# A graph attention layer with residual and layer norm: the turn and the product of the score spread in different steps, three loads a step earlier, and the last batch's residual add on VectorE

## The chip, the core and the metric

The kernel runs on one core of one Trainium2 chip. The metric is device microseconds of one execution, lower is better. Engines are called by the profile's names: PE is TensorE, DVE is VectorE, ACT is ScalarE, POOL is GpSimd, SP is the engine that issues the DMAs.

## What is computed

Eight graphs (batches) of 2048 nodes with 512 features. The weights are shared.

```python
Wh  = x @ W                                   # (8, 2048, 512)
s_i = Wh @ a1;  s_j = Wh @ a2                 # one number per node each
e   = leaky(s_i[:, :, None] + s_j[:, None, :])        # leaky: 0.2 on the negative side
e   = where(adj > 0, e, -9e15)
attention = softmax(e, axis=1)                # over i, for each column j
h   = leaky(einsum('bij,bjf->bif', attention, Wh))
out = layernorm(x + h)                        # over the 512 features, eps 1e-5
```

## The kernel before

**Tiles and steps.** The nodes of a batch are 16 tiles of 128. A tile of columns j gives a 128 x 2048 score: `rectify` (ACT, L517) forms leaky(s_i + s_j), `mask_score` (DVE, L890) adds the turned mask and takes the maximum, `exponential` (ACT, L525 and L529), `split_prob` (ACT, L541) and `low_prob` (DVE, L901) give the probabilities as two float16 halves. `split_x`, `low_x`, the DMA transpose `turn_x`, `project` (PE, L691, 12 matmuls), `split_value` and `low_value` give the values of a tile as two halves. PE sums four tiles of j (a group) into a row tile of the output with 12 matmuls (`rows`, L712 to L714), `keep_first` (ACT) or `add_rows` (DVE, L951) takes the bank into `acc`. There are four banks `main0` to `main3`.

Every engine has its own program, written as one loop over steps `step(b, l)`. In a step PE forms four row tiles (k = 0 to 3) with `project` between k = 1 and k = 2, and the other engines work on tiles that PE needs some steps later: the score of tile l + 5 and the projection of tile l + 4. A step number l runs from 4 to 19 for batch b, and steps 16 to 19 are already the first four of the next batch on PE. The engines are bound only by semaphores, so they can be ahead of each other or behind. All order is written out by hand: what stands earlier in an engine's step is waited for first.

**The next batch's s_i.** The scores of batch b + 1 need s_i of all its nodes, spread over all 128 partitions. It is made beside the steps of batch b. SP loads the 16 tiles of x into a ring of four (`load_stat`, L287) in the step ahead of their use. DVE forms their two dot products (`sum_tile`, L805) and ACT their absolute sums (L478), at the steps of `SUMS`: tiles 0 to 2 in step 4, 3 to 5 in step 5, 6 to 8 in step 6, 9 to 11 in step 7, 12 to 15 in step 8. Each four of them are spread together, at the steps of `SPREADS` (6, 7, 8, 9, numbered 0 to 3): POOL splits s_i into three bfloat16 parts (`parts`, L406 and L410), PE turns these into rows (`turn_parts`, L669, into the bank `aux`), DVE multiplies by a pattern (`part_rows`, L845), PE spreads by a product with ones (`spread_sums`, L674, into `aux` again), ACT copies `aux` to `si_next` (`take_spread`, L498). `SPREADS` 10 is the same for the largest absolute sum. `switch` (DVE, L879) copies `si_next` to `si`, and the first `rectify` of the next batch follows it.

**The end of a batch.** In steps 12 to 19, in groups of two or three row tiles: ACT scales (`scale_rows`, L572), POOL adds x (L422), DVE takes mean and variance, POOL forms the two coefficients, ACT normalises (L579), SP stores (L360). The last batch has a loop of its own over its row tiles, one by one: DVE L951, ACT L572, POOL L450 (the add of x), DVE L1033 and L1036 (statistics), POOL L457, L458, L460, L462 (coefficients), ACT L655 (normalise), SP L373 (store of two tiles).

Of the kernel before, what the change touches and what calls it, by code (L numbers as in the profile page):

```python
# [5 lines left out]
def graph_attention_resnorm(nc, x, adj, w, a, out):  # L6
# [51 lines left out]
    with ctx:  # L58
# [139 lines left out]
        rstd_part = sem("rstd_part")  # L198
        pow_done = sem("pow_done")
        last_pow = sem("last_pow")  # L200
        rstd_done = sem("rstd_done")
        norm_done = sem("norm_done")
        sums_vec = sem("sums_vec")
# [68 lines left out]
        def _(sp):  # L272
# [40 lines left out]
            def step(b, l):  # L313
                if real(b, l, CAST - 1):
                    turn_mask(b, l)
                if real(b, l, CAST + 1):

                    pb_, pt = place(b, l + CAST + 1)
                    for c in range(CS):
                        k = CS * pt + c  # L320
                        r, ck = pt // PAIR, CS * (pt % PAIR) + c
                        wait(sp, cast_done, pb_, CS * STEPS, k - RING + 1)
                        sp.dma_start(
                            adj_sb[:, k % RING, :, :],
                            adj_rows[pb_, :, CR * ck:CR * ck + CR, r * PAIR * P:(r + 1) * PAIR * P],
                        ).then_inc(adj_in[k % RING], 16)
                if real(b, l, TURN):

                    pb_, pt = place(b, l + TURN)
                    wait(sp, xlo_done, pb_, STEPS, pt - 1)  # L330
                    sp.dma_start(x_sb[:, pt % 2, :], x_rows[pb_, pt, :, :]).then_inc(x_in[pt % 2], 16)
                if follows(b):

                    for t in (SUMS[FIRST] if l == FIRST else ()) + SUMS.get(l + 1, ()):
                        load_stat(b + 1, t)
                e = ends(b, l, 0)
                if e is not None:
                    for t in ENDS[e]:
# [27 lines left out]
            for t in range(STEPS + RING):  # L366
                if t < STEPS:
                    load_resid(B - 1, t)
                if t >= RING and t % 2:

                    n = t - RING - 1
                    wait(sp, norm_done, B - 1, STEPS, n + 2)
                    sp.dma_start(out_rows[B - 1, :, n:n + 2, :], acc[:, n:n + 2, :]).then_inc(last_stored, 16)  # L373
            for e in range(len(ENDS)):
                sp.wait_ge(stored[e], 16 * (B - 1) + LEAD[stored[e].name])
            sp.wait_ge(last_stored, 16 * STEPS // 2)


        @block.gpsimd
        def _(pool):  # L380
# [60 lines left out]
            pool.wait_ge(whi_done, 1)  # L441
            nc.gpsimd.tensor_tensor(w_lo[:, :, :], w_scaled, w_hi[:, :, :], ALU.subtract).then_inc(wlo_done, 1)
            run(pool, step)
            for t in range(STEPS + 2):
                if 1 <= t <= STEPS:

                    n = t - 1
                    wait(pool, hleaky_done, B - 1, STEPS, n + 1)
                    wait(pool, xres_in[n % RING], B - 1, 16 * STEPS // RING, 16 * (n // RING + 1))
                    nc.gpsimd.tensor_tensor(acc[:, n, :], acc[:, n, :], x_ring[:, n % RING, :], ALU.add).then_inc(resid_done, 1)  # L450
                if t >= 2:

                    n, q = t - 2, t % 2
                    wait(pool, last_bn, 0, 0, n + 1)
                    wait(pool, norm_done, B - 1, STEPS, n - 1)
                    wait(pool, last_rstd, 0, 0, n)
                    nc.gpsimd.tensor_scalar(vareps[:, q:q + 1], mv[:, q, 1:2], EPS, None, ALU.add).then_inc(last_vareps, 1)  # L457
                    nc.gpsimd.tensor_scalar(less[:, q:q + 1], mv[:, q, 0:1], -1.0, None, ALU.mult).then_inc(last_vareps, 1)  # L458
                    wait(pool, last_vareps, 0, 0, 2 * n + 2)
                    nc.gpsimd.tensor_tensor(rstd[:, q, 0:1], vareps[:, q:q + 1], half[:, 0:1], ALU.pow).then_inc(last_pow, 1)  # L460
                    wait(pool, last_pow, 0, 0, n + 1)
                    nc.gpsimd.tensor_tensor(offset[:, q, 0:1], less[:, q:q + 1], rstd[:, q, 0:1], ALU.mult).then_inc(last_rstd, 1)  # L462


        @block.scalar
        def _(act):
# [115 lines left out]
            def step(b, l):  # L582
# [10 lines left out]
                    for k in range(IT):  # L593
                        keep_first(0, k)
                rows(l - 1, IT - 1)
                if spreads(b, l - 1) in range(GROUPS):
                    take_spread(b + 1, SPREADS[l - 1])
                soon = b < 0 and l < STEPS
                if real(b, l, SCORE) and soon:
                    split_x(b, l)  # L600
                if real(b, l, SCORE):
                    exponential(b, l)
                    if not soon:
                        split_x(b, l)
                pb_, pt = place(b, l + RECT)
                if upfront(pb_, pt + GT - 1) and not first_group(pb_, pt + GT - 1):

# [37 lines left out]
            rectify(0, 2)  # L645
            rectify(0, 3)
            run(act, step)
            for t in range(STEPS + 3):
                if t < STEPS:
                    scale_rows(B - 1, t)  # L650
                if t >= 3:

                    n = t - 3
# [6 lines left out]
        def _(pe):  # L660
# [68 lines left out]
            def step(b, l):  # L729
# [7 lines left out]
                for k in range(IT):  # L737
                    if makes:
                        rows(mb, ml, k)
                    if k == 0 and spreads(b, l) in range(GROUPS):  # L740
                        turn_parts(b + 1, SPREADS[l])
                    if k == 1 and real(b, l, SPLIT):
                        project(b, l)
                if b < 0 and l == STEPS - TURN:

                    pe.wait_ge(wtop_part, 3)
                    spread_max(0)
                if spreads(b, l) is not None:

                    if SPREADS[l] == GROUPS:  # L750
                        wait(pe, spread_read, b + 1, GROUPS + 1, GROUPS)
                        spread_max(b + 1)
                    else:
                        spread_sums(b + 1, SPREADS[l])


            lead(pe, main_done, parts_turned)
# [17 lines left out]
        def _(dve):  # L775
# [190 lines left out]
            def step(b, l):  # L966
# [13 lines left out]
                if b < 0 and l == STEPS - SCORE:  # L980
                    scales(0)
                rows(l - 1, IT - 1)
                if l == STEPS - RECT and follows(b):
                    switch(b + 1)
                if l == STEPS - SCORE and not (b < 0):
                    take_unscale(b)
                if spreads(b, l - 1) == GROUPS:
# [34 lines left out]
            run(dve, step)  # L1022

            add_rows(B - 1, END0 - 1, IT - 1)
            for t in range(STEPS + 2):
                if t < STEPS:
                    add_rows(B - 1, END0 + t // IT, t % IT)
                if t >= 2:

                    n = t - 2  # L1030
                    wait(dve, resid_done, B - 1, STEPS, n + 1)
                    wait(dve, last_bn, 0, 0, n - 1)
                    nc.vector.bn_stats(bn[:, n % 2, :], acc[:, n, :]).then_inc(bn_part, 1)  # L1033
                    wait(dve, bn_part, B - 1, STEPS, n + 1)
                    wait(dve, last_vareps, 0, 0, 2 * n - 2)
                    nc.vector.bn_aggr(mv[:, n % 2, :], bn[:, n % 2, :]).then_inc(last_bn, 1)  # L1036


# [21 lines left out]
```

## Time and profile before

| | us |
|---|---|
| median of 3 runs (lowest, highest) | 1797.19 (1796.57, 1800.47) |
| the profiled execution, its own time | 1797.01 |
| its span | 1795.2 |
| PE busy | 1701.2 (95%) |
| DVE busy | 1508.0 (84%) |
| ACT busy | 1268.1 (71%) |
| POOL busy | 545.9 (30%) |

The time of the profiled execution is 1.8 us more than its span, and 0.2 us under the median. Busy time of PE counts overlapping matmuls once. Work of four engines overlaps all the time, so what a piece costs is read from what waits for it, not from its own length.

### The profile page before, as it was taken

How to read it: one execution, taken by the hardware profiler on the slowest of the kernel's cores; microseconds unless marked ns; L12 is line 12 of the kernel's file. 1: busy time of each engine (PE TensorE's matmuls, PEld its weight loads, DVE VectorE, ACT ScalarE, POOL GpSimd, SP SyncE). 2: the span in 40 equal slices, each digit the busy share in tenths (PEclk: the TensorE clock that was granted, in tenths of full speed). 3: DMA queues.
4: the chain of work that ended last, by engine and by line, in shares of the span. 5: the costliest groups of instructions: out<-in, count | busy, mean ns of one | idle time of the engine just before them, and what ended most of it. 6: DMA issues, size and time to landing. Idle time of an engine off the chain costs nothing.

```text
span 1795.2 us, 24109 instructions
## 1 busy us (share of the span) xinstructions
PE 1701.2 (95%) x7766; PEld 758.0 (42%) x7766; DVE 1508.0 (84%) x2309; ACT 1268.1 (71%) x1595; POOL 545.9 (30%) x517
## 2 busy tenths in 40 slices
PE   2499999999999999999999999999999999999996
PEld 0144444444444444443444444444444444444443
DVE  8879979699897988979798897979979798896744
ACT  4787668866697757967679665886668866697524
POOL 3001107321272104712046120651117320271007
PEclk9999999999999999999999999999999999999998
DMA  6997778887698777998679877798778886698324
GB/s 196 268 237 211 184 204 216 255 216 183 188 257 245 207 174 197 263 226 214 172 215 259 225 205 179 218 254 226 178 204 224 248 214 173 193 257 225 85 47 153
DMA packets 613806, 372.30 MB, mean 207 GB/s; under 512 B 416432, under 2 KB 547504, under 8 KB 613680
## 3 DMA queue, kind: packets, MB, share of 16 engines
q1 hardware_dynamic: 613680, 370.76, 77.3%
q8 instruction: 62, 1.02, 0.2%
q14 instruction: 64, 0.52, 0.1%
HBM read 236.45 MB, written 33.55 MB: 150 GB/s over the span
## 4 chain that ended last, share of the span: by engine, by line
PE 60%; DVE 13%; issue 9%; DMA 7%; ACT 6%; SPq 3%; POOL 2%; DVEq 0%; ACTq 0%; POOLq 0%
PE main L712 15%; PE main L713 15%; PE main L714 15%; PE proj L691 13%; DMA xt<-x_parts 3%; DVE prob_lo L901 2%; ACT acc L579 2%; DVE acc L951 2%; DVE junk_d L805 2%; DMA x_ring<-in_x 2%; DVE score L890 1%; POOL part_of L406 1%; DMA out_y<-acc 1%; SPq L308 1%; DVE mask L930 1%
## 5 line engine op out<-in xcount | busy, mean ns | idle before, releaser
L712 PE MATMUL main<-val_hi,prob_hi 128*128 128x512 f16 x2032 | 772.8, 380 | 0.1
L713 PE MATMUL main<-val_lo,prob_hi 128*128 128x512 f16 x2032 | 771.8, 380 | 0.0
L714 PE MATMUL main<-val_hi,prob_lo 128*128 128x512 f16 x2032 | 771.7, 380 | 0.0
L691 PE MATMUL proj<-w_hi,xt 128*128 128x512 f16 x1024 | 326.7, 380 | 20.1 <-DMA xt<-x_parts 20.1
L901 DVE TENSOR_TENSOR prob_lo<-score,prob_hi 128x2048 f16<-128x2048 f32 x124 | 283.6, 2287 | 52.5 <-ACT prob_hi L541 52.5
L951 DVE TENSOR_TENSOR acc<-main,acc 128x512 f32<-128x512 f32 x384 | 261.0, 680 | 72.3 <-PE main L714 71.9
L712 PEld LDWEIGHTS main<-val_hi,prob_hi 128*128 128x128 f16 x2032 | 199.0, 98 | 242.6 <-issue 8.8
L714 PEld LDWEIGHTS main<-val_hi,prob_lo 128*128 128x128 f16 x2032 | 199.2, 98 | 241.2 <-issue 2.5
L713 PEld LDWEIGHTS main<-val_lo,prob_hi 128*128 128x128 f16 x2032 | 199.2, 98 | 233.1 <-issue 1.7
L890 DVE CUSTOM_DVE_ANT_0 score<-mask_t,score 128x2048 f32<-128x2048 bf16 x124 | 286.3, 2309 | 0.3 <-issue 0.3
L541 ACT ACTIVATE prob_hi<-score 128x2048 f16<-128x2048 f32 x124 | 235.9, 1902 | 68.2 <-PE main L714 68.2
L422 POOL TENSOR_TENSOR acc<-acc,x_ring 128x512 f32<-128x512 f32 x112 | 177.3, 1607 | 326.8 <-ACT acc L572 326.8
L517 ACT ACTIVATE score<-si,s 128x2048 f32<-128x2048 f32 x124 | 246.7, 1990 | 12.1 <-DVE prob_lo L901 12.1
L529 ACT ACTIVATE score<-score,negm 128x2048 f32<-128x2048 f32 x124 | 248.4, 2003 | 4.2
L930 DVE TENSOR_SCALAR mask<-adj_sb 128x1024 bf16<-128x1024 int32 x256 | 209.9, 821 | 0.0
L691 PE MATMUL proj<-w_lo,xt 128*128 128x512 f16 x512 | 194.6, 380 | 0.0
L406 POOL CAST part_of<-s 128x4 bf16<-128x4 f32 x28 | 24.4, 872 | 547.1 <-DVE s_next L805 547.1
L915 DVE SCALAR_TENSOR_TENSOR val_lo<-proj,inv,val_hi 128x512 f16<-128x512 f32 x128 | 95.4, 745 | 96.4 <-ACT val_hi L548 96.4
L691 PEld LDWEIGHTS proj<-w_hi,xt 128*128 128x128 f16 x1024 | 100.4, 98 | 146.8 <-DMA xt<-x_parts 26.9
L548 ACT ACTIVATE val_hi<-proj,inv 128x512 f16<-128x512 f32 x128 | 87.2, 681 | 102.0 <-PE proj L691 101.9
L525 ACT ACTIVATE negm<-peak 128x1 f32<-128x1 f32 x128 | 25.6, 200 | 189.1 <-DVE peak L890 189.0
L428 POOL TENSOR_SCALAR vareps<-mv 128x3 f32<-128x3 f32 (+1 forms) x42 | 90.0, 2142 | 210.2 <-DVE mv L963 199.7
(98 smaller groups left out, 1390.8 us busy)
## 6 DMA issues: line engine op xcount, KB each, us to landing
adj_sb<-in_adj SPq DMA_DIRECT2D x256, 512.0 KB, 4.7
x_ring<-in_x SPq DMA_DIRECT2D x240, 256.0 KB, 5.2
x_sb<-in_x SPq DMA_DIRECT2D x128, 256.0 KB, 5.3
out_y<-acc SPq DMA_DIRECT2D x28, 768.0 KB, 3.9
out_y<-acc SPq DMA_DIRECT2D x22, 512.0 KB, 3.0
prob_hi<-in_x SPq DMA_DIRECT2D x4, 1024.0 KB, 10.7
mask_t<-mask SPq DMA_TRANSPOSE x256, 3.3
xt<-x_parts SPq DMA_TRANSPOSE x128, 3.8
```

The lines of the kernel that those rows point to most:

```text
L422: nc.gpsimd.tensor_tensor(acc[:, t, :], acc[:, t, :], x_ring[:, t % RING, :], ALU.add).then_inc(resid_done, 1)
L517: nc.scalar.activation(score_of(b, t), si[:, :], ACT.Prelu, bias=s2[:, t:t + 1], alpha=ALPHA).then_inc(rect_done, 1)
L529: nc.scalar.activation(score_of(pb_, pt), score_of(pb_, pt), ACT.Exp, bias=negm[:, q:q + 1], accum_out=colsum[:, q:q + 1]).then_inc(exp_do ...
L541: nc.scalar.activation(prob_hi[:, pt % (2 * GT), :], score_of(pb_, pt), ACT.Copy).then_inc(phi_done, 1)
L691: last = nc.tensor.matmul(proj[:, :], xt[:, pt % 2, side, k * P:(k + 1) * P], r_[:, k, :], start=(k == 0 and n == 0), stop=(k == KT - 1 an ...
L712: nc.tensor.matmul(main[k][:, :], ph, val_hi[:, first + j, :], start=(j == 0), stop=False)
L713: nc.tensor.matmul(main[k][:, :], ph, val_lo[:, first + j, :], start=False, stop=False)
L714: last = nc.tensor.matmul(main[k][:, :], pl, val_hi[:, first + j, :], start=False, stop=(j == GT - 1))
L890: nc.vector.tensor_tensor_reduce(out=score_of(pb_, pt), in0=mask_t[:, pt % MT, :], in1=score_of(pb_, pt), scale=1.0, scalar=-3.0e38, op0=A ...
L901: nc.vector.tensor_tensor(prob_lo[:, pt % (2 * GT), :], score_of(pb_, pt), prob_hi[:, pt % (2 * GT), :], ALU.subtract).then_inc(plo_done, 1)
L930: nc.vector.tensor_scalar(mask[:, pt % 2, :, CR * c:CR * c + CR, :].rearrange("p j i q -> p i j q"), adj_sb[:, k % RING, :, :].rearrange(" ...
L951: nc.vector.tensor_tensor(acc[:, it, :], main[k][:, :], acc[:, it, :], ALU.add).then_inc(freed_vec, 1)
```

## The change

Three parts.

1. `turn_parts` on PE stands at the end of its step (behind row tile k = 3) where it stood behind k = 0. `part_rows` (DVE), `spread_sums` (PE) and `take_spread` (ACT) of that spread stand in the next step: `part_rows` behind the masked maximum and the last `add_rows` of the step before, `spread_sums` between row tile k = 1 and `project`, `take_spread` behind `exponential` and `split_x`, where it stood ahead of them. `switch` (DVE) stands behind the second `add_rows` of step 10, where it stood ahead of `low_prob`.
2. The x tiles 0 to 2 of the next sums are loaded in step 19 of the batch before (l == LAST - 1), where they were loaded in step 4, in front of tiles 3 to 5.
3. In the last batch's loop DVE adds x and forms `vareps` and `less`, and POOL keeps the power and the product. ACT's normalise follows two turns behind the scaling, not three. The last store of two row tiles is two stores of one.

```diff
@@ SP
-                    for t in (SUMS[FIRST] if l == FIRST else ()) + SUMS.get(l + 1, ()):
+                    for t in SUMS.get(l + 1, ()):
                         load_stat(b + 1, t)
+                if l == LAST - 1 and follows(b + 1):
+                    for t in SUMS[FIRST]:
+                        load_stat(b + 2, t)
...
-                    wait(sp, norm_done, B - 1, STEPS, n + 2)
-                    sp.dma_start(out_rows[B - 1, :, n:n + 2, :], acc[:, n:n + 2, :]).then_inc(last_stored, 16)
+                    for m, c in ((n, 2),) if n + 2 < STEPS else ((n, 1), (n + 1, 1)):
+                        wait(sp, norm_done, B - 1, STEPS, m + c)
+                        sp.dma_start(out_rows[B - 1, :, m:m + c, :], acc[:, m:m + c, :]).then_inc(last_stored, 16)
@@ ACT, step
-                if spreads(b, l - 1) in range(GROUPS):
-                    take_spread(b + 1, SPREADS[l - 1])
                 soon = b < 0 and l < STEPS
                 if real(b, l, SCORE) and soon:
                     split_x(b, l)
...
                     exponential(b, l)
                     if not soon:
                         split_x(b, l)
+                if spreads(b, l - 1) in range(GROUPS):
+                    take_spread(b + 1, SPREADS[l - 1])
@@ PE, step
-                    if k == 0 and spreads(b, l) in range(GROUPS):
-                        turn_parts(b + 1, SPREADS[l])
+                    if k == 1 and spreads(b, l - 1) in range(GROUPS):
+                        spread_sums(b + 1, SPREADS[l - 1])
                     if k == 1 and real(b, l, SPLIT):
                         project(b, l)
+                    if k == IT - 1 and spreads(b, l) in range(GROUPS):
+                        turn_parts(b + 1, SPREADS[l])
@@ DVE, step
-                if l == STEPS - RECT and follows(b):
-                    switch(b + 1)
+                if spreads(b, l - 1) in range(GROUPS):
+                    part_rows(b + 1, SPREADS[l - 1])
...
                 rows(l, 1)
-                if spreads(b, l) in range(GROUPS):
-                    part_rows(b + 1, SPREADS[l])
+                if l == STEPS - RECT and follows(b):
+                    switch(b + 1)
@@ DVE, last batch
-            for t in range(STEPS + 2):
+            for t in range(STEPS + 1):
                 if t < STEPS:
                     add_rows(B - 1, END0 + t // IT, t % IT)
-                if t >= 2:
-                    n = t - 2
+                if t >= 1:
+                    n, q = t - 1, (t - 1) % 2
+                    wait(dve, hleaky_done, B - 1, STEPS, n + 1)
+                    wait(dve, xres_in[n % RING], B - 1, 16 * STEPS // RING, 16 * (n // RING + 1))
+                    wait(dve, resid_done, B - 1, STEPS, 0)
+                    nc.vector.tensor_tensor(acc[:, n, :], acc[:, n, :], x_ring[:, n % RING, :], ALU.add).then_inc(resid_done, 1)
                     wait(dve, resid_done, B - 1, STEPS, n + 1)
...
+                    nc.vector.tensor_scalar(vareps[:, q:q + 1], mv[:, q, 1:2], EPS, None, ALU.add).then_inc(last_vareps, 1)
+                    nc.vector.tensor_scalar(less[:, q:q + 1], mv[:, q, 0:1], -1.0, None, ALU.mult).then_inc(last_less, 1)
```

PE, the first spread of batch 0, before: the turn (L669) stands between the first two row tiles of a step. The product (L674) stands 48 matmuls later, at the step's end.

```order
L714 MATMUL main<-val_hi,prob_lo 128x512
L669 MATMUL aux<-ident_b,part_of 12x128
L712 MATMUL main<-val_hi,prob_hi 128x512
...
L714 MATMUL main<-val_hi,prob_lo 128x512
L674 MATMUL aux<-part_row,ones_b 128x512
L712 MATMUL main<-val_hi,prob_hi 128x512
```

The same place after the change (the numbers of lines are smaller by five): the turn (L664) is followed by two row tiles of the next step, and the product (L669) stands in front of `project`.

```order
L664 MATMUL aux<-ident_b,part_of 12x128
L707 MATMUL main<-val_hi,prob_hi 128x512
L708 MATMUL main<-val_lo,prob_hi 128x512
L709 MATMUL main<-val_hi,prob_lo 128x512
...
L709 MATMUL main<-val_hi,prob_lo 128x512
L669 MATMUL aux<-part_row,ones_b 128x512
L686 MATMUL proj<-w_hi,xt 128x512
```

The turn moved 48 matmuls later, and between turn and product stand 24 matmuls where 48 stood.

DVE, a step with a spread in it, before: `part_row` (L845) is the ninth of these instructions.

```order
L890 ISA score,peak<-mask_t,score 128x2048
L890 ISA peak 128x1
L951 TENSOR_TENSOR acc<-main,acc 128x512
L901 TENSOR_TENSOR prob_lo<-score,prob_hi 128x2048
L951 TENSOR_TENSOR acc<-main,acc 128x512
L930 TENSOR_SCALAR mask<-adj_sb 128x4x2x128
L938 SCALAR_TENSOR_TENSOR x_parts<-x_sb,small,x_parts 128x512
L909 RECIPROCAL inv<-colsum 128x1
L951 TENSOR_TENSOR acc<-main,acc 128x512
L845 TENSOR_TENSOR part_row<-aux,own 12x512
```

After the change, in the step behind the turn's:

```order
L884 ISA score,peak<-mask_t,score 128x2048
L884 ISA peak 128x1
L945 TENSOR_TENSOR acc<-main,acc 128x512
L839 TENSOR_TENSOR part_row<-aux,own 12x512
L895 TENSOR_TENSOR prob_lo<-score,prob_hi 128x2048
L945 TENSOR_TENSOR acc<-main,acc 128x512
```

`part_row` has only the masked maximum and one `add_rows` of its step ahead of it.

DVE at the last batch's end, before: three instructions for a row tile.

```order
L951 TENSOR_TENSOR acc<-main,acc 128x512
L1033 BN_STATS bn<-acc 128x6
L1036 BN_AGGR mv<-bn 128x2
```

After: six, with the add of x and the two small operations that stood on POOL.

```order
L945 TENSOR_TENSOR acc<-main,acc 128x512
L1028 TENSOR_TENSOR acc<-acc,x_ring 128x512
L1030 BN_STATS bn<-acc 128x6
L1032 BN_AGGR mv<-bn 128x2
L1035 TENSOR_SCALAR vareps<-mv 128x1
L1036 TENSOR_SCALAR less<-mv 128x1
```

POOL is left with the power and the product of a row tile.

## Rows read from the trace of the kernel before

**Rows 1.** Page, busy us of each engine (share of the span) and instructions.

```profile
PE 1701.2 (95%) x7766; PEld 758.0 (42%) x7766; DVE 1508.0 (84%) x2309; ACT 1268.1 (71%) x1595; POOL 545.9 (30%) x517
```

**Rows 2.** Waits, whole span: waiting engine and line, releaser: us in total, times, longest.

```profile
PE proj L691 <- DMA xt<-x_parts: 20.1, 11, 12.4
PE aux L669 <- POOL part_of L406: 16.3, 9, 2.7
...
ACT si_next L498 <- PE aux L674: 36.1, 15, 3.0
```

**Rows 3.** Windows: PE, PEld, DVE, ACT, POOL busy (instructions), granted clock, DMA share, GB/s.

```profile
1025.00:1050.00 25.00, 22.30 (x96) 9.16 (x94) 24.61 (x49) 16.02 (x26) 8.75 (x10) 0.93 0.77 203
```

**Rows 4.** Timeline of PE, turns and products: start, us, instruction, [idle before <- releaser].

```profile
164.00 0.22 PE L669 MATMUL aux<-ident_b,part_of 128*12 128x128 bf16 x1
375.74 0.22 PE L669 MATMUL aux<-ident_b,part_of 128*12 128x128 bf16 x1
386.36 0.39 PE L674 MATMUL aux<-part_row,ones_b 12*128 12x512 bf16 x1
391.34 0.22 PE L669 MATMUL aux<-ident_b,part_of 128*12 128x128 bf16 x1 [1.90 <-POOL part_of L406]
1035.09 0.26 PE L669 MATMUL aux<-ident_b,part_of 128*12 128x128 bf16 x1 [2.69 <-POOL part_of L406]
```

**Rows 5.** Timeline, DVE and POOL around the spreads of batches 0 and 1.

```profile
147.89 2.28 DVE L890 CUSTOM_DVE_ANT_0 score<-mask_t,score 128x2048 f32<-128x2048 bf16 x1
...
356.87 0.69 DVE L805 CUSTOM_DVE_ANT_0 junk_d<-x_ring,wa 128x512 bf16<-128x512 f32 x1 [2.12 <-DMA x_ring<-in_x]
362.41 2.28 DVE L890 CUSTOM_DVE_ANT_0 score<-mask_t,score 128x2048 f32<-128x2048 bf16 x1
...
388.62 2.58 POOL L406 CAST part_of<-rest 128x4 bf16<-128x4 f32 x1
388.88 2.27 DVE L890 CUSTOM_DVE_ANT_0 score<-mask_t,score 128x2048 f32<-128x2048 bf16 x1
391.08 0.67 DVE L951 TENSOR_TENSOR acc<-main,acc 128x512 f32<-128x512 f32 x1
396.41 0.40 DVE L845 TENSOR_TENSOR part_row<-aux,own 12x512 bf16<-12x512 bf16 x1
401.01 0.73 DVE L915 SCALAR_TENSOR_TENSOR val_lo<-proj,inv,val_hi 128x512 f16<-128x512 f32 x1
```

**Rows 6.** Timeline of SP's queue and POOL, step 19 of batch 0.

```profile
324.99 3.40 POOL L422 TENSOR_TENSOR acc<-acc,x_ring 128x512 f32<-128x512 f32 x2
...
339.10 0.50 SPq L331 DMA_DIRECT2D x_sb<-in_x  x1
344.39 0.38 SPq L360 DMA_DIRECT2D out_y<-acc  x1
```

**Rows 7.** Timeline of the last batch's end; ahead of it one DVE copy.

```profile
431.17 1.23 DVE L879 COPY si<-si_next 128x2048 f32<-128x2048 f32 x1
...
1779.68 0.23 POOL L457 TENSOR_SCALAR vareps<-mv 128x1 f32<-128x1 f32 x1
1781.43 0.69 DVE L951 TENSOR_TENSOR acc<-main,acc 128x512 f32<-128x512 f32 x1 [0.89 <-PE main L714]
1782.38 0.69 DVE L1033 BATCH_NORM_STATS2 bn<-acc 128x6 f32<-128x512 f32 x1 [0.26 <-POOL acc L450]
1782.43 0.23 POOL L457 TENSOR_SCALAR vareps<-mv 128x1 f32<-128x1 f32 x1
1783.11 0.18 DVE L1036 BATCH_NORM_AGGREGATE mv<-bn 128x2 f32<-128x6 f32 x1
...
1790.16 0.57 POOL L460 TENSOR_TENSOR rstd<-vareps,half 128x1 f32<-128x1 f32 x1
1791.04 0.81 ACT L655 ACTIVATE acc<-acc,offset,rstd 128x512 f32<-128x512 f32 x1 [0.82 <-POOL offset L462]
```

**Rows 8.** Groups by line: busy us, mean ns of one, idle before (us).

```profile
L868 DVE TENSOR_SCALAR small<-small 128x1 f32<-128x1 f32 x8 | 1.2, 154 | 0.3
```

More of the change, by code:

```diff
@@ L200, in graph_attention_resnorm @@
         last_pow = sem("last_pow")
+        last_less = sem("last_less")
         rstd_done = sem("rstd_done")
@@ L371, in _ @@
                     n = t - RING - 1
-                    wait(sp, norm_done, B - 1, STEPS, n + 2)
-                    sp.dma_start(out_rows[B - 1, :, n:n + 2, :], acc[:, n:n + 2, :]).then_inc(last_stored, 16)
+                    for m, c in ((n, 2),) if n + 2 < STEPS else ((n, 1), (n + 1, 1)):
+                        wait(sp, norm_done, B - 1, STEPS, m + c)
+                        sp.dma_start(out_rows[B - 1, :, m:m + c, :], acc[:, m:m + c, :]).then_inc(last_stored, 16)
             for e in range(len(ENDS)):
                 sp.wait_ge(stored[e], 16 * (B - 1) + LEAD[stored[e].name])
-            sp.wait_ge(last_stored, 16 * STEPS // 2)
+            sp.wait_ge(last_stored, 16 * (STEPS // 2 + 1))
         @block.gpsimd
@@ L443, in _ @@
             run(pool, step)
-            for t in range(STEPS + 2):
[L445 to L450, printed above, removed]
-                if t >= 2:
[L453 to L462, printed above, removed]
+            for n in range(STEPS):
+                q = n % 2
+                wait(pool, last_vareps, 0, 0, n + 1)
+                wait(pool, norm_done, B - 1, STEPS, n - 1)
+                nc.gpsimd.tensor_tensor(rstd[:, q, 0:1], vareps[:, q:q + 1], half[:, 0:1], ALU.pow).then_inc(last_pow, 1)
+                wait(pool, last_pow, 0, 0, n + 1)
+                wait(pool, last_less, 0, 0, n + 1)
+                nc.gpsimd.tensor_tensor(offset[:, q, 0:1], less[:, q:q + 1], rstd[:, q, 0:1], ALU.mult).then_inc(last_rstd, 1)
         @block.scalar
@@ L647, in _ @@
             run(act, step)
-            for t in range(STEPS + 3):
+            for t in range(STEPS + 2):
                 if t < STEPS:
                     scale_rows(B - 1, t)
-                if t >= 3:
-                    n = t - 3
+                if t >= 2:
+                    n = t - 2
                     wait(act, last_rstd, 0, 0, n + 1)
@@ L747, in step @@
                     spread_max(0)
[L748 to L754, printed above, removed]
+                if spreads(b, l) == GROUPS:
+                    wait(pe, spread_read, b + 1, GROUPS + 1, GROUPS)
+                    spread_max(b + 1)
             lead(pe, main_done, parts_turned)
@@ L1024, in _ @@
             add_rows(B - 1, END0 - 1, IT - 1)
-            for t in range(STEPS + 2):
+            for t in range(STEPS + 1):
                 if t < STEPS:
                     add_rows(B - 1, END0 + t // IT, t % IT)
-                if t >= 2:
-                    n = t - 2
+                if t >= 1:
[4 more added lines that the diff above has]
+                    nc.vector.tensor_tensor(acc[:, n, :], acc[:, n, :], x_ring[:, n % RING, :], ALU.add).then_inc(resid_done, 1)
                     wait(dve, resid_done, B - 1, STEPS, n + 1)
-                    wait(dve, last_bn, 0, 0, n - 1)
-                    nc.vector.bn_stats(bn[:, n % 2, :], acc[:, n, :]).then_inc(bn_part, 1)
+                    nc.vector.bn_stats(bn[:, q, :], acc[:, n, :]).then_inc(bn_part, 1)
                     wait(dve, bn_part, B - 1, STEPS, n + 1)
-                    wait(dve, last_vareps, 0, 0, 2 * n - 2)
-                    nc.vector.bn_aggr(mv[:, n % 2, :], bn[:, n % 2, :]).then_inc(last_bn, 1)
+                    nc.vector.bn_aggr(mv[:, q, :], bn[:, q, :]).then_inc(last_bn, 1)
+                    wait(dve, last_bn, 0, 0, n + 1)
+                    wait(dve, last_rstd, 0, 0, n - 1)
+                    nc.vector.tensor_scalar(vareps[:, q:q + 1], mv[:, q, 1:2], EPS, None, ALU.add).then_inc(last_vareps, 1)
+                    nc.vector.tensor_scalar(less[:, q:q + 1], mv[:, q, 0:1], -1.0, None, ALU.mult).then_inc(last_less, 1)
 _INS = ["x", "adj", "L0_gnn_W", "L0_gnn_a"]
```

## The prediction

> **What bounds the kernel now.** I read the page first. PE is busy for 95% of the span, DVE for 84% [rows 1]: if DVE, ACT or POOL gets faster, that brings nothing by itself. What can be won is the time in which PE stands still, and what comes before its first and after its last matmul. So the second view is the list of waits of PE [rows 2]: 20.1 us for the transposed x, of which 12.4 us is one wait at the start, and 16.3 us in nine waits of the turn (L669) for POOL's last part. The change touches the second, not the first.
>
> The third view is the granted clock by windows. It is at 2.4 GHz nearly everywhere; in three windows of 25 us its mean is 0.93, and I show the first [rows 3]. There PE had just stood still for 2.69 us in the turn's wait, at 1035.09 [rows 4]. The other two windows (1250 to 1275, 1450 to 1475) also hold one such wait each. In such a window the granted clock fell to 1.2 GHz for a while, and a mean of 0.93 is 25 x 0.07 = 1.75 us of PE's work lost.
>
> The fourth view is the timeline of PE around the turns. In batch 1 the first turn is at 375.74, its product at 386.36: 48 matmuls in 10.4 us, so 0.216 us each, 2.6 us a row tile, 13.6 us for a step with a turn and a product. The second turn waited 1.90 us, to 391.34 [rows 4].
>
> Why does it wait? POOL's last cast starts at 388.62 and takes 2.58 us, to 391.20: it ends with DVE's masked maximum (388.88 to 391.15) and not sooner [rows 5]. POOL started late because DVE's sums were late. DVE had waited 2.12 us in step 4 for the x ring to be filled (356.87). Batch 0 is the control: its first turn came 16.1 us behind the masked maximum of step 5 (147.89, 164.00), in batch 1 only 13.3 us (362.41, 375.74) [rows 4, 5], so DVE stands 2.8 us later against PE in batch 1. The nine waits of [rows 2] all lie in batches 1 to 6, and none in batch 0.
>
> **The change part by part.**
>
> *The load, a step earlier.* It takes the 2.12 us away from DVE. Three issues of about 0.5 us now stand in SP's queue in step 19, behind the load of x_sb (339.10, 0.50 us) and in front of the store (344.39) and the transpose of x. They wait for POOL's last residual add of the batch, which ends at 328.4; so they are issued by 341.1, and the store waits for the normalise until 344.39 anyway [rows 6]. Cost: 0; if the cover of 3.3 us were gone, at most 1.5 us on the transpose for the next projection, 7 times.
>
> *The turn at the end of its step.* It stands 48 matmuls later, 10.4 us. POOL's parts were 1.9 us late at worst in [rows 4] and 2.7 us in [rows 2], so they are now ready 7.7 us or more before the turn. The nine waits go: 16.3 us. With them goes what lowered the clock, 3 x 1.75 = 5.2 us. Sum 21.5 us. Bounds: 16.3 us, if the clock falls all the same, and 23 us, if the list misses 0.1 to 0.2 us at each wait: from the first turn of batch 1 to the second it is 15.6 us, 2.0 us over the step of 13.6 us, where the list has 1.90.
>
> *What is late next: the product.* It now waits for `part_rows` in the middle of DVE's next step. In batch 1 PE would begin step 7 at 386.36 (the product is gone from the end of step 6) and reach the product 24 matmuls later, at 391.5. DVE has `part_rows` behind the masked maximum and one `add_rows`: 391.08 + 0.6 + 0.4 = 392.1 with the old lateness, 390.0 without the 2.12 us [rows 5]. So 1.5 us are to spare with the earlier load, and 0.6 us would be missing without it. I take 0.
> The other early limit is `val_lo` of tile 11, which the first row tile of step 8 needs. It ends at 401.01 + 0.73 = 401.74 before [rows 5]; without the 2.12 us, and the 0.33 us of `part_rows` that step 6 no longer holds, at 399.3. PE begins step 8 at 386.36 + 13.6 = 400.0. To spare: 0.7 us, the thinnest margin of all. Bounds: 0, and 0.4 us in each of six batches, 2.4 us. I take 0.
>
> *`take_spread` and `switch`.* ACT waited 36.1 us in all for the product [rows 2], in front of `exponential` and `split_x`. Now these go first, and only `rectify` stands behind the wait. In step 10 PE's product is at about 5.6 us from the step's start, ACT's copy of 0.6 us at 6.3 us, DVE's `switch` (1.23 us and a small copy [rows 7]) ends at 7.8 us, `rectify` (2.0 us, the page) at 9.9 us. The masked maximum of step 11 is needed at 13 us. Cost: 0, and the wait is 36.1 us off the head of ACT's step, which bounds nothing.
>
> *The last batch's end.* Before, POOL is the bound: from one `vareps` to the next it takes 2.75 us (1779.68, 1782.43), PE gives a row tile every 2.6 us. PE's last row tile is taken by DVE at 1781.43, and ACT normalises the last at 1791.04, 9.6 us behind. After: DVE's turn for a row tile is add_rows 0.60 (start to start), the add of x 0.72 (like L951, and the statistics wait for its end), statistics to aggregate 0.73 (1782.38, 1783.11), to `vareps` 0.22, and two small ones of 0.15 us [rows 7, 8] that overlap, 0.08 each. Sum 2.43 us, under PE's 2.6, so nothing piles up. From 1781.43: 2.43 for the row tile before, then 0.72 + 0.73 + 0.22 + 0.15 for the last, 1785.68; POOL 0.14 later, the way from the end of POOL's cast (391.20) to the turn (391.34) [rows 4, 5]; 0.88 from the power's start to ACT's start (1790.16, 1791.04); 0.81 for ACT: 1787.51. Before, ACT ended at 1791.85 [rows 7]. Gain 4.3 us. What follows, the store, 3.3 us to the span's end, I leave as it is; one row tile in place of two can only shorten it.
> The add of x is not in the trace on DVE. Bounds: 0.31 us, a quarter of the copy of 2048 [rows 7], and 1.27 us, what POOL took for it. By the lower the gain is 4.7 us. By the upper DVE's turn is 3.0 us, 0.4 us over PE's, and after 15 row tiles 6 us late, plus 0.55 us in the last: the end comes 2.4 us later than before. I take 0.69 us, since L951 is the same operation on the same shape.
>
> Beside it there is a rule against this part. [rows 5] show POOL's cast of 512 numbers take 2.58 us, until DVE's operation with two SBUF inputs ended. The Trainium skill, SBUF — State Buffer, section "SBUF: two separate sides", says that a DVE operation with two SBUF inputs and a GpSimd operation that reads SBUF exclude each other for their whole length. The trace agrees with it in that row. By that rule the new add of x, which has two SBUF inputs, meets POOL's product of the row tile before: POOL waits up to 0.7 us, or DVE up to 0.2 us. The first hits no path but the normalise of a row tile that isn't last, the second makes DVE's turn 2.63 us, and the sum would be 0.5 us worse.
>
> **Sum.** 21.5 + 4.3 = 25.8 us. The profiled execution took 1797.0 us (0.2 under the median), so 1771.2 us, 1.4% faster.
>
> **Rivals.**
> 1. *The margins are not there.* DVE is still late, by locks with POOL or by another wait in step 4, and the product takes over the turn's wait: with the 0.6 us of above in 24 products, 14.4 us, so 1785.6 us. For it: DVE is nearly full in these steps (24.61 of 25 us in [rows 3]). Against: batch 0, where DVE stood 2.8 us earlier and PE never waited. Chance 0.08.
> 2. *DVE becomes the bound at the end.* By the upper bound of the add of x 4.3 + 2.4 = 6.7 us are missing: 1777.9 us. Against it: L951 with 0.69 us. Chance 0.07.
> 3. *Slower.* The product in the middle of the step is the place. All 28 products wait, because `part_rows` stands behind the masked maximum, and POOL's parts now start behind the turn, beside just this maximum, and hold it up. If DVE is later than I estimate by 2.4 us or more (1.5 us of margin and 25.8 / 28 = 0.9 us a product) the gain is used up. With 1.1 us a product it is 30.8 us: 1802.0 us. For it: the thin margin. Against: beside POOL's cast of 2.58 us the maximum took 2.27 us, and 2.28 us in batch 0 [rows 5], so POOL did not hold it up. Chance 0.04.
> 4. *More than this.* PE's waits for the transposed x, 20.1 - 12.4 = 7.7 us [rows 2], shrink too, since ACT and DVE have more room: down to 1763.5 us. Against: the change moves nothing in steps 12 to 18, where ACT and DVE have the batch's end to do beside their steps. Chance 0.06.
>
> **How the numbers follow.** The forecast, both gains in full give or take 2 to 4 us, has 0.75; its own range is 1768 to 1775 us. To hold 8 in 10 with rival 2 and part of rivals 1 and 4 I give 1767 to 1778. What a measurement of this kernel can tell from no change is about 0.2%, 3.6 us. Faster by more: the forecast and rivals 1, 2 and 4, 0.95, less 0.01 for cases between: 0.94. Within: 0.02. Slower: rival 3, 0.04.
>
> **What the new profile would show.** The waits of PE: none or nearly none of the turn for POOL; of the product for DVE's `part_rows` under 2 us in all; of the main matmuls for `val_lo` under 3 us in steps 8. No window with a clock under 1.00 between 100 and 1750 us. The waits of DVE and ACT for x_ring gone. At the end: DVE L1028 of about 0.7 us, ACT's last normalise some 6 us behind DVE's last add_rows. It would be wrong if a product waits half a microsecond in most steps, or if DVE's turn in the last loop is over 2.6 us.

## The result: 1772.7 us, and where the 25 us came from

| | us |
|---|---|
| before, median of 4 (lowest, highest) | 1797.81 (1796.57, 1800.47) |
| changed, median of 4 | 1772.68 (1771.18, 1773.60) |
| ratio, 95% interval | 0.986 (0.9846, 0.9875) |
| span of the profiled execution, before and changed | 1795.2, 1770.9 |

The change makes the kernel 1.4% faster: 25.1 us less, where 25.8 us was forecast. The forecast time was 1771.2 us.

The list of waits of PE in the changed kernel (us in total, times, longest), against [rows 2]:

```profile
PE proj L686 <- DMA xt<-x_parts: 21.4, 11, 12.8
...
PE aux L669 <- DVE part_row L839: 0.2, 1, 0.2
```

The turn (now L664) has no line left: its 16.3 us are gone. The wait for the transposed x is nearly what it was (20.1 us before): 1.7 us longer in the start, and 5.9 us behind it, where it was 6.3 us. No wait of DVE or ACT for the x ring is in the list any more.

The timeline of PE shows one project of the same tile early (step 4 of batch 0) and one late (step 19 of batch 6). Before:

```profile
140.60 0.38 PE L691 MATMUL proj<-w_hi,xt 128*128 128x512 f16 x1
...
1628.42 0.38 PE L691 MATMUL proj<-w_hi,xt 128*128 128x512 f16 x1
```

Changed:

```profile
143.26 0.38 PE L686 MATMUL proj<-w_hi,xt 128*128 128x512 f16 x1
...
1609.44 0.38 PE L686 MATMUL proj<-w_hi,xt 128*128 128x512 f16 x1
```

That cuts the span in three. The middle took 1487.8 us and takes 1466.2 us: 21.6 us won (forecast 21.5). The waits account for 16.1 us (turn and product) and 0.4 us (transposed x), so that 5.1 us are left for the clock (5.2 in the forecast). The end took 166.7 us and takes 161.5 us: 5.3 us won (forecast 4.3). The start is 2.7 us longer. 21.6 + 5.3 - 2.7 = 24.2, the difference of the spans (24.3) to the rounding.

The 2.7 us arise before 97 us, and up to there both kernels do the same in the same order. The windows of 50 to 100 us show it (PE busy first, with the number of matmuls; the clock is the number behind POOL's). Before:

```profile
50.00:75.00 25.00, 9.58 (x36) 3.72 (x36) 18.97 (x27) 20.75 (x21) 0.00 (x0) 1.00 1.08 284
75.00:100.00 25.00, 19.78 (x89) 8.43 (x90) 21.10 (x25) 20.11 (x24) 0.00 (x0) 1.00 1.16 259
```

Changed, and the wait of PE in the second window:

```profile
50.00:75.00 25.00, 10.56 (x36) 3.93 (x36) 17.53 (x24) 19.50 (x19) 0.00 (x0) 0.63 1.07 277
75.00:100.00 25.00, 17.06 (x77) 7.15 (x77) 22.24 (x27) 20.84 (x24) 0.00 (x0) 1.00 1.07 240
...
96.63 0.39 PE L686 MATMUL proj<-w_hi,xt 128*128 128x512 f16 x1 [2.68 <-DMA xt<-x_parts]
```

In the first window PE ran partly at 1.2 GHz in the changed kernel (granted clock 0.63), but did 36 matmuls, as before. The 12 that it did less up to 100 us are missing in the second window, at a clock of 1.00, and there `project` waited 2.68 us for transposed x; the same `project` before (93.82) didn't wait. Nor does the clock order the other profiled executions of this case: two of the runs below reach step 4 of batch 0 at 142.03 us with a clock of 1.00 in both windows (the transpose moved), and at 141.26 us with 0.70 in the first (load and order). In all thirteen this place lies between 140.60 and 143.26 us. So 2.7 us is the draw of one execution, its cause is open, and differences of under some 2 us between medians below are not read as more than that. Where a smaller one matters, the middle of the span is compared, which the start does not touch.

The clock now holds at 2.4 GHz from the window of 75 us to PE's end, without the three falls of [rows 3].

Batch 1 in the changed kernel, where [rows 4, 5] showed the stall (timeline of PE and DVE):

```profile
388.23 0.22 PE L664 MATMUL aux<-ident_b,part_of 128*12 128x128 bf16 x1
389.07 2.29 DVE L884 CUSTOM_DVE_ANT_0 score<-mask_t,score 128x2048 f32<-128x2048 bf16 x1
391.88 0.40 DVE L839 TENSOR_TENSOR part_row<-aux,own 12x512 bf16<-12x512 bf16 x1
393.67 0.38 PE L669 MATMUL aux<-part_row,ones_b 12*128 12x512 bf16 x1
```

DVE has part_row at 392.28, PE comes to the product at 393.67: 1.4 us to spare, where the forecast had 1.5 us.

POOL, whose work on the next parts now starts behind this turn, did not hold up the masked maximum: it took 2.29 us here and 2.27 us before.

The last row tiles in the changed kernel (timeline of DVE, POOL and ACT):

```profile
1762.45 0.69 DVE L945 TENSOR_TENSOR acc<-main,acc 128x512 f32<-128x512 f32 x1
...
1764.85 0.68 DVE L1028 TENSOR_TENSOR acc<-acc,x_ring 128x512 f32<-128x512 f32 x1
1764.95 0.98 POOL L454 TENSOR_TENSOR rstd<-vareps,half 128x1 f32<-128x1 f32 x1 [1.78 <-DVE vareps L1035]
...
1767.60 0.81 ACT L650 ACTIVATE acc<-acc,offset,rstd 128x512 f32<-128x512 f32 x1 [0.55 <-POOL offset L457]
```

The add of x takes DVE 0.68 us (forecast 0.69). From the last add_rows (1762.45) to the last add of x it is 2.40 us (forecast 2.43), to ACT's end 5.96 us (forecast 6.08). From there to the span's end it is 2.5 us, where it was 3.3 us.

### The profile page after: what moved, and what is told of

Same layout as the page of the kernel before. It is cut to its first block, busy times and chain, and to the rows that moved or that the text cites. A ratio compares the mean times of both kernels' runs of the same rounds, so it can differ in the third digit from the quotient of the medians.

```text
span 1770.9 us, 24112 instructions
## 1 busy us (share of the span) xinstructions
PE 1696.9 (96%) x7766; PEld 757.3 (43%) x7766; DVE 1520.0 (86%) x2357; ACT 1265.2 (71%) x1595; POOL 522.5 (30%) x469
## 4 chain that ended last, share of the span: by engine, by line
PE 74%; DVE 10%; issue 6%; ACT 4%; DMA 4%; SPq 1%; DVEq 0%; ACTq 0%; POOLq 0%; POOL 0%
PE main L707 19%; PE main L709 19%; PE main L708 19%; PE proj L686 16%; DMA xt<-x_parts 3%; DVE prob_lo L895 2%; DVE acc L945 2%; ACT acc L574 1%; DVE mask L924 1%; DVE junk_d L809 1%; DMA out_y<-acc 1%; DVE junk_d L799 1%; DVE x_parts L932 1%; ACT acc L567 1%; DVE score L884 1%
## 5 line engine op out<-in xcount | busy, mean ns | idle before, releaser
L686 PE MATMUL proj<-w_hi,xt 128*128 128x512 f16 x1024 | 327.8, 381 | 21.5 <-DMA xt<-x_parts 21.4
L412 POOL CAST part_of<-s 128x4 bf16<-128x4 f32 x28 | 17.3, 619 | 538.2 <-DVE s_next L799 343.0
L932 DVE SCALAR_TENSOR_TENSOR x_parts<-x_sb,small,x_parts 128x512 f16<-128x512 f32 x128 | 123.6, 966 | 28.0 <-ACT x_parts L554 28.0
```

The costliest lines, as they stand in the source:

```text
L686: last = nc.tensor.matmul(proj[:, :], xt[:, pt % 2, side, k * P:(k + 1) * P], r_[:, k, :], start=(k == 0 and n == 0), stop=(k == KT - 1 an ...
```

## The experiments

Times are medians. Runs of one group were made on one chip, beside the kernel before.

### First group: the parts alone

**The load alone** (tiles 0 to 2 a step earlier):

```diff
-                    for t in (SUMS[FIRST] if l == FIRST else ()) + SUMS.get(l + 1, ()):
+                    for t in SUMS.get(l + 1, ()):
                         load_stat(b + 1, t)
+                if l == LAST - 1 and follows(b + 1):
+                    for t in SUMS[FIRST]:
+                        load_stat(b + 2, t)
```

> The kernel before with the earlier load alone; turn and product stand where they stood. Theory (the late turn is what is needed beside the load): batch 0 of the kernel before shows how much room there is without DVE's wait for the x ring: POOL's last cast ends at 176.7 for a turn at 177.6, and at 204.8 for a turn at 204.9. In the changed kernel DVE is still 1.2 to 1.8 us later against PE in batches 1 to 6 than in batch 0. So about 1.2 to 1.8 us of the turn's wait remain in each of these six batches, 9 us in all where there were 16.3, each too short to lower the clock: a gain of 7.3 + 5.2 = 12.5 us, 1785.3 us beside 1797.8. Rival 1 (the x ring is the whole cause): no wait of the turn is left, gain 21.5 us, 1776.3 us. Rival 2 (DVE makes up the wait elsewhere in any case, the load is idle): gain under 2 us.

Measured: 1786.2 us beside 1797.5, ratio 0.9938 (0.9923, 0.9953). Its waits of PE:

```profile
PE proj L695 <- DMA xt<-x_parts: 19.3, 11, 11.8
...
PE aux L673 <- POOL part_of L410: 9.9, 12, 1.1
```

The theory stands: 9.9 us of the turn's wait remain (9 expected), no single one over 1.1 us, and the clock does not fall between 100 and 1750 us. The twelve waits are two in each of batches 1 to 6.

**The order alone** (the hunks of PE, ACT and DVE's step; loads as before; the diff shows PE's moves):

```diff
-                    if k == 0 and spreads(b, l) in range(GROUPS):
-                        turn_parts(b + 1, SPREADS[l])
+                    if k == 1 and spreads(b, l - 1) in range(GROUPS):
+                        spread_sums(b + 1, SPREADS[l - 1])
...
+                    if k == IT - 1 and spreads(b, l) in range(GROUPS):
+                        turn_parts(b + 1, SPREADS[l])
```

> The kernel before with the later turn and product alone; the x tiles are loaded in step 4 as before. Theory: the turn never waits, but DVE is about 1.6 us later in steps 5 to 9 than in the changed kernel, where the product of step 9 already waited 0.1 to 0.3 us in three batches. So the product waits for part_rows, 1.5 to 1.8 us in each of six batches, some 10 us in all, and the clock stays up: gain 21.5 - 10 = 11.5 us, 1786.3 us. Rival 1 (the later turn is the whole cause, the load does nothing): gain 21.5 us, 1776.3 us. Rival 2 (the product's wait replaces the turn's one for one): waits of 16 us with the clock falling, gain under 3 us.

Measured: 1785.7 us, ratio 0.9933 (0.9914, 0.9952). Waits, PE's and DVE's:

```profile
PE aux L674 <- DVE part_row L844: 7.3, 11, 0.8
...
DVE junk_d L804 <- DMA x_ring<-in_x: 13.5, 6, 2.7
```

The 7.3 us of product waits stand where the turn's 16.3 us stood (10 expected), none of them over 0.8 us, and the clock does not fall between 100 and 1750 us. The turn doesn't wait. Both rivals fall.

**The end alone** (the whole third part of the change; the diff shows DVE's new lines):

```diff
+                    nc.vector.tensor_tensor(acc[:, n, :], acc[:, n, :], x_ring[:, n % RING, :], ALU.add).then_inc(resid_done, 1)
...
+                    nc.vector.tensor_scalar(vareps[:, q:q + 1], mv[:, q, 1:2], EPS, None, ALU.add).then_inc(last_vareps, 1)
+                    nc.vector.tensor_scalar(less[:, q:q + 1], mv[:, q, 0:1], -1.0, None, ALU.mult).then_inc(last_less, 1)
```

> The kernel before with the last batch's end alone changed. Theory: 4.3 us as forecast and 0.8 us because the last store has one row tile, together 5.2 us: 1792.6 us. From DVE's last add_rows to the span's end 8.5 us, where it was 13.7. Rival (the end only looks shorter because PE ended in another phase against POOL): gain under 3 us.

Measured: 1792.8 us (10 runs), ratio 0.9972 (0.9960, 0.9983), 4.7 us less, by the interval 3.1 to 7.2 us. From DVE's last add_rows (1782.26) to the span's end (1790.7) it is 8.4 us, where it was 13.7 us. The theory stands.

**Load and order, without the end:** the changed kernel with the last batch's loops as before (the diff of the two runs above together).

> The changed kernel without its third part: load and order together, the last batch's end as before. Theory: the two together give 21.6 us, which neither gives alone, so 1776.2 us; no turn waits, products wait under 1 us in all. If the parts simply add (rival), this gain is the sum of the gains of the two single runs.

Measured: 1777.0 us, ratio 0.9887 (0.9872, 0.9902), 20.5 us less. Products wait 1.6 us in all, twice, 0.8 us each. The single gains, 11.2 and 11.8 us, sum to 23.0. Medians are too coarse to tell whether that is more than 20.5, so I take the middle of the span in the profiled executions, from `project` of step 4 in batch 0 to that of step 19 in batch 6:

| run | from | to | middle | less than before |
|---|---|---|---|---|
| before | 140.60 | 1628.42 | 1487.8 | |
| load alone | 140.99 | 1617.59 | 1476.6 | 11.2 |
| order alone | 142.78 | 1616.36 | 1473.6 | 14.2 |
| load and order | 141.26 | 1609.26 | 1468.0 | 19.8 |

The theory stands (20.5 us where 21.6 us was expected; products waited 1.6 us, where under 1 us was), and the gains do not add: 11.2 + 14.2 = 25.4, and together they are 19.8 us. The waits with the 5.2 us of the clock give the same numbers: the load 16.3 - 9.9 + 5.2 = 11.6 us, the order 16.3 - 7.3 + 5.2 = 14.2 us, both 16.3 - 1.6 + 5.2 = 19.9 us. Either part alone shortens the waits enough that the clock stays up, so the sum of the two counts the 5.2 us twice. The waits alone come near to adding: 6.4 and 9.0 us, and 14.7 us together.

### Second group: what was still waited for

The changed kernel again came to 1773.6 us on this chip.

> The changed kernel once more, on the chip of the next three runs, to compare them with. 1772.7 us, give or take 1.5 us.

In this execution products waited 1.3 us, in two places; in the first one 0.2 us.

**The transpose of x ahead of the store.** PE still waits 5.9 us for transposed x in steps 16 to 18. The changed kernel's timeline of SP's queue and DVE in step 16 of batch 0 shows why:

```profile
303.05 1.76 DVE L932 SCALAR_TENSOR_TENSOR x_parts<-x_sb,small,x_parts 128x512 f16<-128x512 f32 x1
...
310.08 0.39 SPq L365 DMA_DIRECT2D out_y<-acc  x1
310.58 1.97 SPq L356 DMA_TRANSPOSE xt<-x_parts  x1
```

The halves of x are complete at 304.8; the transpose is issued at 310.6, behind a store that waited for ACT.

```diff
                 e = ends(b, l, 2)
+                late = e is not None and e < len(ENDS) - 1
+                if late and real(b, l, SCORE):
+                    turn_x(b, l)
                 if e is not None:
                     store(b, e)
-                if real(b, l, SCORE):
+                if real(b, l, SCORE) and not late:
                     turn_x(b, l)
```

> The changed kernel, and in steps 14 to 18 SP issues the transpose of x ahead of the store. Theory for the 5.9 us that PE still waits for transposed x in steps 16 to 18: the halves of x are ready at 304.8, but SP's queue has the store in front, which waits for ACT's normalise until 310.1, so the transpose is issued 5.5 us late. With the order turned these waits go: 5.9 us, 1766.8 us, and the list keeps only the two waits of the start. Rival (the transpose or its DMA is slow by itself beside the other transfers): the waits stay, no change.

Measured: 1766.7 us, 6.9 us less than the changed kernel beside it (5.6 us in the middle of the span: 1467.0 and 1461.4 us). The same place:

```profile
305.17 1.61 SPq L359 DMA_TRANSPOSE xt<-x_parts  x1
308.87 0.40 SPq L368 DMA_DIRECT2D out_y<-acc  x1
```

The list of PE's waits for x is down to two, both at the start.

**The last store as a pair:**

```diff
-                    for m, c in ((n, 2),) if n + 2 < STEPS else ((n, 1), (n + 1, 1)):
+                    for m, c in ((n, 2),):
```

> The changed kernel with the last store as one of two row tiles. Theory (the forecast missed 0.9 us at the end because it left the store as it was): from ACT's last normalise to the span's end 3.3 us in place of 2.5 us, the rest the same. Rival (the single store isn't the cause): 2.5 us.

Measured in a single execution: 1773.1 us. Span 1771.2 us, and ACT's last normalise:

```profile
1767.12 0.81 ACT L650 ACTIVATE acc<-acc,offset,rstd 128x512 f32<-128x512 f32 x1 [0.55 <-POOL offset L457]
```

From its end (1767.93) to the span's end it is 3.3 us, in place of 2.5. The single store is worth 0.8 us, read in this one profile; the time alone couldn't show it.

**The bank of row tile 14 behind the next probabilities.** In the changed kernel ACT does this at the border of steps 19 and 4 (PE begins step 4 at 349.3):

```profile
350.25 0.60 ACT L560 ACTIVATE acc<-main 128x512 f32<-128x512 f32 x1 [3.79 <-DMA out_y<-acc]
350.75 1.90 ACT L536 ACTIVATE prob_hi<-score 128x2048 f16<-128x2048 f32 x1
```

It waits for the store of row tile 14, and the probabilities that DVE needs stand behind it.

```diff
+                if l == FIRST:
+                    rows(l - 1, IT - 2)
                 rows(l - 1, IT - 1)
...
-                rows(l, 2)
+                if l != LAST - 1:
+                    rows(l, 2)
```

> As the run with the transpose ahead of the store, and ACT takes the bank of row tile 14 behind the first probabilities of the next step. Theory for DVE being 1.2 to 1.8 us later in batches 1 to 6 than in batch 0: in step 19 ACT waits 3.8 us for the store of row tiles 14 and 15 before it may write row tile 14, and the next probabilities stand behind it. With the order turned DVE's masked maximum of step 5 starts as early against PE as in batch 0, and no product waits. Time: 0 to 1.5 us less than the run before it. Rival (the lateness is DVE's own work): it stays over 1 us.

Measured: 1763.6 us, 3.1 us less than the run with the transpose moved (3.3 us in the middle of the span), where up to 1.5 us was expected. The timeline now:

```profile
348.11 1.91 ACT L539 ACTIVATE prob_hi<-score 128x2048 f16<-128x2048 f32 x1 [1.86 <-PE main L715]
349.93 1.06 ACT L563 ACTIVATE acc<-main 128x512 f32<-128x512 f32 x2
```

The probabilities start 0.3 us behind PE's step 4 (347.85) and not 1.4 us. No product waits. In the run with the transpose moved they did, in four places, and their sum is the size of the gain. From the waits of that run:

```profile
PE aux L672 <- DVE part_row L842: 2.9, 4, 0.8
```

This is the best version: ratio to the kernel before 0.981 (0.9795, 0.9826), and 0.9797 (0.9783, 0.9812) when it was run again in the third group.

### Third group: what each part is worth in the best version

> The best version once more, beside the next two on the same chip: 1763.6 us, give or take 1.5 us.

Measured: 1762.9 us.

**The old order in the best version** (turn, product, part_rows, take_spread and switch back):

> The best version, with turn, product, part_rows, take_spread and switch back where the kernel before had them. Theory: the later turn only covers DVE's lateness, which came from the x ring (2.1 to 2.8 us) and from ACT's wait for the store (1.2 to 1.8 us). With both gone DVE stands in every batch as in batch 0 of the kernel before, where no turn waited, so the old order does as well: no wait of the turn over 0.2 us, 1763.6 us. Rival (the order is worth something by itself): turns wait about 0.7 us twice in each of six batches, as in the run with the load alone, 8 us, 1772 us.

Measured: 1767.7 us, 4.8 us more. Neither theory nor rival holds: the turn waits 3.7 us in eight places, the first of them in batch 0. POOL and PE there:

```profile
204.10 2.58 POOL L415 CAST part_of<-rest 128x4 bf16<-128x4 f32 x1
...
206.83 0.22 PE L670 MATMUL aux<-ident_b,part_of 128*12 128x128 bf16 x1 [0.33 <-POOL part_of L415]
```

The cast ends at 206.68, when PE had already waited. Step 8 sums four tiles and leaves the old order no room at all, even with DVE in time. So the order is worth 4 to 5 us by itself.

**The old load in the best version** (tiles 0 to 2 in step 4):

> The best version, with x tiles 0 to 2 loaded in step 4 again. Theory: DVE waits 2 to 3 us for the x ring in step 4 of six batches, and is later than in the best version by this, but starts 1.2 to 1.8 us earlier than in the run with the order alone, so the product waits are between 0 and 0.8 us twice in a batch: 2 to 5 us in all, 1767 us. Rival: no product waits, since the margin of 1.5 us at the product of step 7 holds, 1763.6 us.

Measured: 1780.7 us, 17.8 us more, where 4 us was expected. A miss, and the largest. The waits:

```profile
PE aux L671 <- DVE part_row L841: 13.5, 12, 1.9
...
DVE junk_d L801 <- DMA x_ring<-in_x: 22.2, 6, 4.1
```

The product waits, 13.5 us, and 2.5 us more for transposed x (16.7 and 14.2 us) are 16.0 of the 17.8 us. DVE waits 22.2 us for the ring, in the run with the order alone 13.5 us. In batch 1, SP issues these loads at 353.56, and PE projects at 352.85, 0.7 us earlier. In the run with the order alone, SP issued them at 352.59 and PE projected at 353.72, 1.1 us later. The run with the old load in the best version (PE and SP's queue):

```profile
352.85 0.38 PE L688 MATMUL proj<-w_hi,xt 128*128 128x512 f16 x1
...
353.56 1.85 SPq L288 DMA_DIRECT2D x_ring<-in_x  x4
```

The run with the order alone:

```profile
352.59 1.38 SPq L287 DMA_DIRECT2D x_ring<-in_x  x3
...
353.72 0.38 PE L691 MATMUL proj<-w_hi,xt 128*128 128x512 f16 x1
```

The loads stand behind the store, which waits for ACT's normalise, and behind the turned masks. With the other waits gone PE comes 1.8 us earlier against this chain. The loads became the latest thing in step 4, and what the earlier probabilities had won for DVE was lost to the wait for the ring. I had taken DVE's lateness as a sum of two pieces; it is the later of two.

## Why the prediction was right, point by point, and where it wasn't

- *The nine turn waits and the clock, 21.5 us:* 21.6 us. The mechanism (POOL's last cast ends late because the sums are late, because of the ring) is borne out by the two runs with one part alone: each half shortens the wait, and only both end it. That the clock stays up is seen in both; its 5.2 us are what the middle leaves over (5.1 us), and no run changes the clock alone.
- *A second condition of the wait, which the forecast doesn't weigh:* the last cast takes 2.58 us beside the masked maximum. The cast before it, of the same shape, is quick (timeline of POOL in the kernel before):

```profile
388.08 0.19 POOL L406 CAST part_of<-rest 128x4 bf16<-128x4 f32 x1
```

  With 0.19 us the last cast would have ended at 388.8, and PE stood ready for the turn at 389.4 (391.34 less the wait of 1.90). So, by these rows, DVE's lateness made the wait together with this overlap; in batch 0 the cast took 2.58 us too (174.10, 202.20), early enough. A change that takes the overlap away would be a rival to this one; no run here tries it.
- *The early load costs nothing:* right. In batch 0 the three loads are issued at 341.76, ACT's normalise ends at 346.47, and the transpose of x follows 0.5 us behind (346.98), as before (normalise to 344.37, transpose at 344.87).
- *The product's margin at step 7, 1.5 us:* 1.4 us in batch 1, for which it was worked out. In the same profile it is 1.2, 1.0, 0.7, 0.6 and 0.8 us in batches 2 to 6 (2.6 us in batch 0), so one batch didn't stand for all.
- *"The thinnest margin of all" at `val_lo`:* this step failed. No matmul of a step 8 waited for `val_lo`. The thin place is the product of the third spread, in step 9: it waited 0.22 us once in the first profile of the changed kernel, 0.7 and 0.6 us in the second. A product of step 7 waited too, 0.8 us in one batch in the run of load and order (814.98), and 0.7 and 0.6 us in two batches in the one with the transpose moved (812.63, 1234.46), so the margin of step 7 isn't there in every batch. I worked it out for batch 1 and step 7 only. DVE sums four tiles in step 8, not three, and is about 1 us later against PE behind it: in batch 1 of the changed kernel the product has 1.6 us to spare in step 8 and 0.6 us in step 9. In the changed kernel's batch 5, step 9 (timeline of DVE and PE):

```profile
1265.14 0.40 DVE L839 TENSOR_TENSOR part_row<-aux,own 12x512 bf16<-12x512 bf16 x1
...
1265.60 0.39 PE L669 MATMUL aux<-part_row,ones_b 12*128 12x512 bf16 x1 [0.22 <-DVE part_row L839]
```

- *Batch 0 as the control:* only partly. Between batch 0 and the others lay not the ring alone but also ACT's wait for the store in front of the next probabilities, 3.1 us in the kernel before (347.50) and 3.8 us in the changed one. The forecast named one cause for the 2.8 us; the runs show two, of which the later one counts.
- *`take_spread` and `switch` behind other work:* no cost seen. ACT's waits for the product fell from 36.1 to 18.8 us.
- *The end, 4.3 us:* 5.3 us. DVE's turn and the last chain came within 0.12 us of the working. The term that was mis-sized is the one that I left as it was: the store of one row tile, 2.5 us where the store of two takes 3.3 us, 0.8 us.
- *Rivals 1 and 2:* not seen. Products waited 0.2 us in all in place of 14.4 us, and the add of x took 0.68 us.
- *Rival 3 (slower):* its mechanism is there, but not its size. Products do wait when DVE is late: 13.5 us in the run with the old load in the best version. DVE was never late by the 2.4 us that it needed in the changed kernel.
- *Rival 4 (more than this):* not seen. 5.9 us of waits for transposed x stayed behind the start; the run with the transpose moved shows that they hung on SP's order.
- *The rule on the two SBUF inputs:* it is seen at one place at the end. POOL's power of row tile 14 took 0.98 us beside DVE's add of x (1764.95, 1764.85), where it takes 0.54 us otherwise; DVE was not held up (0.68 us), and the sum did not change. DVE's add starts first and POOL is held. This agrees with the Trainium skill, SBUF — State Buffer, section "SBUF: two separate sides". The price here is nothing, since POOL has time. In the row of the forecast the cast's record begins 0.26 us ahead of the masked maximum's (388.62, 388.88), and yet it is the cast that is held; so from the starts in the records alone it can't be told which of the two will be.
- *1.5 us between forecast and median:* the profiled execution (1772.85 us) won 0.1 us more than forecast in the middle and 1.0 us more in the end, and lost 2.7 us in the start. That the time came so near is in part luck: two differences of opposite sign, and the start's is the draw of one execution.
- *Slips in the working:* the forecast and rivals 1, 2 and 4 have 0.96 together, not 0.95. By the lower bound of the add the end would gain 5.1 us, not 4.7, since the add stands twice in the last chain. The turn's wait of 2.29 us isn't in the window of 1250 to 1275: it ended at 1249.87, just ahead of it. None of them moves the time.

## What to carry to other kernels

When an engine written as hand-ordered steps waits for a neighbour, measure how late that neighbour stands against it in each step, and find what made it late; here a queue of in-order waits did it three times (the x ring behind loads and masks, the transpose behind a store, the probabilities behind a bank that waited for a store). Put what the bottleneck needs next in front of what waits for something slow. Causes of lateness need not add: here the later one counted, so taking one away showed the other, and gains that share a term (the clock) add to too much. Work out a margin in the fullest step, not in a typical one.

## What the runs showed of the hardware

The clock's fall does not follow from the length of a wait alone. In the kernel before, waits of the turn of 2.04 us (619.13) and 2.50 us (820.45) passed without one, and those of 2.29, 2.35 and 2.69 us were followed by it. In the run with the end alone, the same waits, from 2.0 to 2.5 us, were followed by five falls. The window around 619 us, before:

```profile
615.00:640.00 25.00, 21.81 (x100) 9.25 (x98) 24.90 (x44) 16.86 (x24) 7.54 (x10) 1.00 0.74 192
```

and in the run with the end alone:

```profile
615.00:640.00 25.00, 22.54 (x96) 9.29 (x95) 24.68 (x44) 16.10 (x24) 7.24 (x10) 0.93 0.73 188
```

Each fall is 0.07 of 25 us, 1.75 us of PE's work. Behind waits of 1.9 us or less no fall was seen between 100 and 1750 us in any run here: the load alone (1.1 us at most) and the order alone (0.8 us) had none. In the start of the changed kernel a wait of 2.68 us (96.63) passed without a fall too.
